# Transformer layer on eight cores: weight folds moved in the attention windows, a small fp32 matmul a cycle later and in halves, a product on GpSimd, row tiles every seven units

### What is the reference?

```python
# attention
h = layernorm(x)
q, k, v = (h @ w_qkv + b_qkv)            # split in heads
q = q + (q @ a_q) @ b_q * 2              # LoRA per head, the same for each head
v = v + (v @ a_v) @ b_v * 2
x = x + merge(softmax(q k^T / 8) v) @ w_proj + b_proj
# feed-forward with ternary weights and 8-bit activations
h = layernorm(x)
g = silu(bitlinear(h, w_gate)); u = bitlinear(h, w_up)
x = x + bitlinear(g * u, w_down)
# bitlinear: weights round(w / mean|w|) clipped to -1..1, rows scaled by 127 / max|row| and rounded
```

### What does the change do?

Five things are done. The fold's matmul goes from bank 6, cycle 2, to bank 7, cycle 5, between the first row sums and the second q/k unit, which in those windows runs whole in cycle 6; VectorE adds the fold after the first transpose (`den_lo`). Folds and the sum of weight means begin a window earlier. The fp32 matmul is issued after the scores of cycle 2 instead of at the end of cycle 1, and is split in two column halves. The product with the values (`norm_out`) is done by GpSimd for windows 0 to 27 and by VectorE for 28 to 31. In the feed-forward stage the row tiles come every seven units instead of six, with the reloads put at the units to match.

```diff
-TERN_W0, NA = 16, 32
+TERN_W0, NA = 17, 32
-RELOAD_AT = ((0, 8, 14, 20), (0, 4, 10, 16))
+RELOAD_AT = ((0, 8, 15, 22), (0, 5, 12, 19))
+POOL_W = 28
...
-    FOLD[_r + 1 if _r + 1 < TERN_W0 else _r + 2] = (*FOLD_ORDER[_r // 2], _r % 2)
+    FOLD[_r if _r < TERN_W0 - 1 else _r + 1] = (*FOLD_ORDER[_r // 2], _r % 2)
...
+    def normed(s, w):
+        return at("onp", s, w) if w < POOL_W else at("onm", s, w)
...
 # GpSimd, at the start of window w
+                if 0 < w <= POOL_W:
+                    norm_out(e, s, w - 1)
...
+    def norm_out(e, s, w):
+        j, qw = divmod(w, 4)
+        e.wait_ge(*at("spr", s, w))
+        e.wait_ge(*at("pvc", s, w))
+        mark(e.tensor_tensor(o_fm[:, j, qw * 512:(qw + 1) * 512], pvs[:], dsb[:, 1, :], ALU.mult), "onp", s, w)
...
 # ScalarE and VectorE, feed-forward
-                        ln2_act(e, s, g + 1, n - LN2_FF * (g == 0), 6, 2)
+                        ln2_act(e, s, g + 1, n - LN2_FF * (g == 0), 7, 2)
-                        ln2_dve(e, s, g + 1, n - LN2_FF * (g == 0), 6)
+                        ln2_dve(e, s, g + 1, n - LN2_FF * (g == 0), 7)
...
 # VectorE, window w
+                    pj_at(w, 1)
                     norm_rec(w - 1)
-                    if s == 0 and w in FOLD:
-                        fold_round(*FOLD[w])
-                    if s == 0 and w == TERN_W0:
-                        wmean()
-                    pj_at(w, 1)
                     norm_spread(w - 1)
                     norm_out(w - 1)
...
                 den_lo(w)
+                if s == 0 and w in FOLD:
+                    fold_round(*FOLD[w])
+                if s == 0 and w == TERN_W0 - 1:
+                    wmean()
                 weights(w, 1)
...
 # TensorE
-                    if s == 0 and w in FOLD:
-                        e.wait_ge(*at("fold", *FOLD[w]))
-                    elif s == 0 and w == TERN_W0:
-                        e.wait_ge(*at("wmean", "m"))
-                    else:
-                        e.wait_ge(*at("rec", s, w - 1))
+                    e.wait_ge(*at("rec", s, w - 1))
...
-                mark(e.matmul(PS[:, 6, 0:16], quad[:].rearrange("p a b c -> p (a b c)"), dnx[:], start=True, stop=True),
+                mark(halves(6, slice(0, 16), quad[:].rearrange("p a b c -> p (a b c)"), dnx[:], True, True),
                      "dmm", s, w)
...
             def qk_b(w, c):
                 j, qw = divmod(w, 4)
-                if j + 1 < NP:
+                if s == 0 and (w in FOLD or w == TERN_W0 - 1):
+                    if c == 5:
+                        e.wait_ge(*at("dlo", s, w))
+                        if w in FOLD:
+                            fold_mm(*FOLD[w])
...
+                    elif j + 1 < NP:
+                        e.wait_ge(*(at("fold", *FOLD[w]) if w in FOLD else at("wmean", "m")))
+                        qk_half(j + 1, 2 * qw + 1, 0, 8)
+                elif j + 1 < NP:
...
                     qk_a(w, 1)
                     extra(w, 1)
+                elif c == 2:
                     if w > 0:
                         den_mm(w - 1)
-                elif c == 2:
-                    bank6(w)
                     qk_a(w, 2)
```

More of the change, by code:

```diff
@@ L50 @@
 NWS, NWQ = 4, 2
-TERN_W0, NA = 16, 32
+TERN_W0, NA = 17, 32
 def sums(w):
-    return range(3 * w, 3 * w + 3) if w < TERN_W0 else range(0)
+    return range(3 * w, 3 * w + 3) if w < TERN_W0 - 1 else range(0)
 def terns(w):
-    n = lambda v: min(NA, (v * NA + 12) // 13)
+    n = lambda v: min(NA, (v * NA + 11) // 12)
     return range(n(w - TERN_W0), n(w - TERN_W0 + 1)) if w >= TERN_W0 else range(0)
@@ L91 @@
 FOLD_ORDER = (("q", 2), ("p", 0), ("q", 3), ("p", 1), ("q", 4), ("p", 2), ("q", 5),
-              ("p", 3), ("q", 6), ("q", 7), ("p", 4), ("p", 5), ("p", 6), ("p", 7))
+              ("p", 3), ("q", 6), ("p", 4), ("q", 7), ("p", 5), ("p", 6), ("p", 7))
 FOLD = {}
 for _r in range(28):
-    FOLD[_r + 1 if _r + 1 < TERN_W0 else _r + 2] = (*FOLD_ORDER[_r // 2], _r % 2)
+    FOLD[_r if _r < TERN_W0 - 1 else _r + 1] = (*FOLD_ORDER[_r // 2], _r % 2)
 FOLD_IN = {v[:2]: w for w, v in FOLD.items() if v[2] == 0}
 WF_PREV = {("q", 2): ("q", 0), ("q", 3): ("q", 2), ("q", 4): ("q", 3), ("q", 5): ("q", 4), ("q", 6): ("q", 5),
-           ("q", 7): ("q", 6), ("p", 4): ("q", 7), ("p", 6): ("p", 4), ("p", 7): ("p", 6),
-           ("p", 0): ("q", 1), ("p", 1): ("p", 0), ("p", 2): ("p", 1), ("p", 3): ("p", 2), ("p", 5): ("q", 7)}
-WF_BUF = {("q", 1): "p", ("p", 4): "q", ("p", 5): "r", ("p", 6): "q", ("p", 7): "q"}
+           ("q", 7): ("q", 6), ("p", 6): ("q", 7), ("p", 7): ("p", 6), ("p", 5): ("q", 7),
+           ("p", 0): ("q", 1), ("p", 1): ("p", 0), ("p", 2): ("p", 1), ("p", 3): ("p", 2), ("p", 4): ("p", 3)}
+WF_BUF = {("q", 1): "p", ("p", 5): "r", ("p", 6): "q", ("p", 7): "q"}
 def build_once(cfg, known):
@@ L228, in build_once @@
         setup lodp fmm fold stat rstd xn tr xcp vmm vev qkm qke
-        sc ex den pvd pvc dlo dcp dad dmm rec spr onm wred wsum wmean wtn
+        sc ex den pvd pvc dlo dcp dad dmm rec spr onm onp wred wsum wmean wtn
         pj bpa pres st2 rs2 xn2 qc xq xi xtr xt gsc
@@ L290, in sp @@
             if s == 0:
+                for kind, j in FOLD_ORDER:
+                    if FOLD_IN[kind, j] == 0:
+                        f_load(e, kind, j)
                 for i in range(NWS):
@@ L429, in reload @@
             if ti == GT:
-                e.wait_ge(*at("onm", s, NWIN - 1))
+                e.wait_ge(*normed(s, NWIN - 1))
             else:
@@ L468, in pool @@
                     q_store(e, j)
+                for kind, j in FOLD_ORDER:
+                    if FOLD_IN[kind, j] == 0:
+                        t_load(e, j)
                 landed(e.dma_start(out=bpb[:], in_=BPB), "bp_in", 0)
@@ L718, in fold_round @@
                 e.wait_ge(*at("wf_" + buf, kind, j))
-                mark(e.tensor_tensor(dst, PS[:, 6, :], wfs[buf][:, hs_], ALU.add), "fold", kind, j, rnd)
+                mark(e.tensor_tensor(dst, PS[:, 7, :], wfs[buf][:, hs_], ALU.add), "fold", kind, j, rnd)
             def qk0_evict(w):
@@ L754, in values @@
                 if w >= 1:
-                    e.wait_ge(*at("onm", s, w - 1))
+                    e.wait_ge(*normed(s, w - 1))
                 mark(e.tensor_copy(pvs[:], PS[:, 6, :]), "pvc", s, w)
@@ L793, in norm_out @@
                 j, qw = divmod(w, 4)
+                if w < POOL_W:
+                    return
                 e.wait_ge(*at("spr", s, w))
@@ L822, in wmean @@
                 e.wait_ge(*at("lodp", "wsum"))
-                mark(e.tensor_scalar(cl(c_wm, 3), PS[:, 6, 0:3], 1.0 / (4096 * 1024), 1e-5,
+                mark(e.tensor_scalar(cl(c_wm, 3), PS[:, 7, 0:3], 1.0 / (4096 * 1024), 1e-5,
                                      ALU.mult, ALU.max), "wmean", "m")
@@ L1143, in fold_mm @@
                     for x in range(4):
-                        m = halves(6, slice(x * 128, (x + 1) * 128),
+                        m = halves(7, slice(x * 128, (x + 1) * 128),
                                    wts[:, j % 2, (4 * rnd + x) * 128:(4 * rnd + x + 1) * 128], Dq[:], True, True)
@@ L1147, in fold_mm @@
                     e.wait_ge(*at(f"wp{j % 2}", j))
-                    m = halves(6, slice(0, 512), Dp[:], wp[:, j, rnd * 512:(rnd + 1) * 512], True, True)
+                    m = halves(7, slice(0, 512), Dp[:], wp[:, j, rnd * 512:(rnd + 1) * 512], True, True)
                 mark(m, "fmm", kind, j, rnd)
@@ L1229, in qk_b @@
                 j, qw = divmod(w, 4)
-                if j + 1 < NP:
+                if s == 0 and (w in FOLD or w == TERN_W0 - 1):
[3 more added lines that the diff above has]
+                            fold_mm(*FOLD[w])
+                        else:
+                            e.wait_ge(*at("wsum", 0))
+                            mark(e.matmul(PS[:, 7, 0:3], onef[:], cl(c_ws, 3), start=True, stop=True), "lodp", "wsum")
+                    elif j + 1 < NP:
+                        e.wait_ge(*(at("fold", *FOLD[w]) if w in FOLD else at("wmean", "m")))
+                        qk_half(j + 1, 2 * qw + 1, 0, 8)
+                elif j + 1 < NP:
                     if c == 5:
@@ L1233, in qk_b @@
                     qk_half(j + 1, 2 * qw + 1, 4 * c - 20, 4 * c - 16)
[L1235 to L1243, removed]
             def extra(w, c):
@@ L1294, in pe @@
                             e.wait_ge(*at("xt", s, XT0_AT[w, 6]))
+                        elif s == 0 and w in FOLD:
+                            e.wait_ge(*at("fold", *FOLD[w]))
                         else:
@@ L1376, in proj @@
         if x % 8 == 0:
-            e.wait_ge(*at("onm", s, 28 + x // 8))
+            e.wait_ge(*normed(s, 28 + x // 8))
         if x == 0:
```

### What does the profiler show before the change?

How to read it: one execution, slowest core, us unless ns; L and a number is a source line. 1 busy time by engine, 2 the same in 40 slices (tenths; PEclk the granted TensorE clock), 3 DMA queues, 4 the chain that set the end, 5 groups by cost and what they waited for, 6 DMA issues and landing times.

```text
span 2784.1 us, 52276 instructions; the slowest of 8 cores (2773.3 to 2784.1 us)
## 1 busy us (share of the span) xinstructions
PE 2645.8 (95%) x18036; PEld 1174.8 (42%) x18069; DVE 1490.0 (54%) x2574; ACT 1506.8 (54%) x1796; POOL 165.2 (6%) x181
## 2 busy tenths in 40 slices
PE   5999999988889999999999999999899999999999
PEld 2433333333344444444444333333344444444444
DVE  5677766656657637356453333333566572753541
ACT  2499998984534415223321999999833341431330
POOL 0000001013021000000000000000210200000000
PEclk9999999999999999999999999999999999999999
DMA  8477768766973332442561000000542433232223
GB/s 197 131 220 227 225 214 224 228 180 189 254 216 104 119 106 101 132 94 80 167 176 48 9 9 9 9 9 2 152 122 90 137 121 99 98 126 88 91 95 117
DMA packets 100807, 349.23 MB, mean 125 GB/s; under 512 B 10192, under 2 KB 14288, under 8 KB 85968
## 3 DMA queue, kind: packets, MB, share of 16 engines
q1 hardware_dynamic: 74944, 282.44, 31.9%
q0 software_dynamic: 25616, 63.45, 9.9%
HBM read 308.10 MB, written 50.33 MB: 129 GB/s over the span
## 4 chain that ended last, share of the span: by engine, by line
PE 81%; DVE 7%; DMA 4%; issue 4%; ACT 2%; DVEq 0%; POOL 0%; ACTq 0%; SPq 0%; POOLq 0%
PE ps_all L1329 27%; PE ps_all L1459 15%; PE ps_all L1208 8%; PE ps_all L1172 8%; PE ps_all L1076 7%; PE ps_all L1184 5%; PE ps_all L1089 3%; PE ps_all L1396 3%; PE ps_all L1433 2%; DMA rl<-s_x 2%; DVE dsb L770 2%; PE ps_all L1096 1%; ACT exps L571 1%; DMA wv<-w_v 1%; PE ps_all L1193 1%
## 5 line engine op out<-in xcount | busy, mean ns | idle before, releaser
L571 ACT ACTIVATE exps<-ps_all 128x1024 bf16<-128x1024 f32 x1024 | 961.2, 1048 | 159.4 <-PE ps_all L1208 157.3
L1329 PE MATMUL ps_all<-gus,xi_fm 128*128 128x512 fp8e4 x4096 | 922.2, 380 | 16.8 <-DVE hbuf L902 16.8
L591 ACT ACTIVATE silu<-ps_all,col 128x512 f32<-128x512 f32 x256 | 175.8, 687 | 764.3 <-PE ps_all L1329 764.0
L1329 PEld LDWEIGHTS ps_all<-gus,xi_fm 128*128 128x128 bf16 x4096 | 392.4, 98 | 460.8 <-issue 27.4
L1459 PE MATMUL ps_all<-ds,hi_fm 128*128 128x512 fp8e4 x2048 | 453.2, 380 | 2.3 <-DVE hi_fm L1048 2.3
L1208 PE MATMUL ps_all<-qk 64*128 64x512 bf16 x2048 | 320.5, 384 | 13.6 <-ACT exps L571 9.6
L1172 PE MATMUL ps_all<-exps,v_tm 128*32 128x512 bf16 (+1 forms) x3072 | 319.8, 390 | 6.2 <-DVE wp L719 4.4
L1459 PEld LDWEIGHTS ps_all<-ds,hi_fm 128*128 128x128 bf16 x2048 | 198.5, 98 | 234.9 <-issue 7.4
L902 DVE SCALAR_TENSOR_TENSOR hbuf<-ps_all,col,silu 128x512 bf16<-128x512 f32 x256 | 191.7, 749 | 109.7 <-ACT silu L591 108.3
L1076 PE MATMUL ps_all<-xn_fm,wqk 128*64 128x512 bf16 x1792 | 234.2, 381 | 9.7 <-DVE dsb L770 9.1
L667 ACT ACTIVATE hqt<-hbuf,col 128x512 f32<-128x512 bf16 x256 | 202.5, 803 | 68.4 <-DVE hq L1036 68.4
(11 more groups left out here) (106 smaller groups left out, 1756.8 us busy)
## 6 DMA issues: line engine op xcount, KB each, us to landing
wst<-w_ffn SPq DMA_DIRECT2D x80, 1024.0 KB, 6.7
gus<-s_g SPq DMA_DIRECT2D x64, 512.0 KB, 4.4
gus<-s_u SPq DMA_DIRECT2D x64, 512.0 KB, 5.3
ds<-s_d SPq DMA_DIRECT2D x128, 256.0 KB, 3.1
xs<-x SPq DMA_DIRECT2D x32, 512.0 KB, 5.6
xr<-x SPq DMA_DIRECT2D x32, 512.0 KB, 4.8
s_x<-xr POOLq DMA_DIRECT2D x32, 512.0 KB, 5.4
rl<-s_x SPq DMA_DIRECT2D x32, 512.0 KB, 6.0
```

Source lines behind the costliest of these rows:

```text
L571: mark(e.activation(ex_tile(n), PS[:, 2 * (n % 3):2 * (n % 3) + 2, :], AF.Exp, scale=ASCALE), "ex", s, n)
L591: mark(e.activation(silu[:, n % 2, :], PS[:, 2 * (n % 2), :], AF.Silu, scale=cl(c_gs + (g % 2) * GT + k)), "si", s, g, n)
L1329: m = e.matmul(PS[:, 2 * (n % 2) + u, :], xi_fm[:, g % 2, cc, k * 128:(k + 1) * 128], gus[:, fw % 2, u, cc * 512:(cc + 1) * 512], start=cc ...
```

### What were the times without the change?

| | before |
|---|---|
| median of 3 runs | 2785.62 us (2783.89 to 2786.54) |
| the profiled execution, its own time | 2785.63 us |
| its span, slowest core (all cores 2773.3 to 2784.1) | 2784.1 us |
| TensorE matmuls busy | 2645.8 us (95%) |
| VectorE busy | 1490.0 us (54%) |
| ScalarE busy | 1506.8 us (54%) |
| GpSimd busy | 165.2 us (6%) |
| granted TensorE clock, mean | 0.991 |

### Faster or slower?

Change in run time: -1.6%.

The kernel after takes 2741.58 us, median of 4 runs (2740.31 to 2744.88), against 2785.31 us before: a ratio of 0.9839, 95% interval 0.9815 to 0.9863, or 43.7 us less. I had forecast 2767 us and a range of 2750 to 2786 us.

The account below looks back on a forecast made before the run. TensorE was taken to bound the kernel in both attention and both feed-forward stages. 2785.6 - 16 (attention waits) - 9 (feed-forward) + 6 (halved matmul) = 2767 us, range 2750 to 2786 us.

Parts of the forecast that it names:

- the price of the halved fp32 matmul: Small fp32 matmul split in column halves: four weight loads of 188 ns instead of two, counted as 6 us lost.
- Waits of the attention parts: TensorE's waits for folded weights, q/k eviction and small matmul should go: together 18.8 us, counted as 16 us gained.
- The strongest way to a slower kernel: All four fp32 loads cost their full 188 ns, 24 us more; waits give back only 15 us: about 2795 us; slower 0.08.
- The small matmul a cycle later: In attention windows, issuing the small fp32 matmul a cycle later removes the 5.1 us of waits before it.
- The product on GpSimd adds nothing: Normalising product on GpSimd takes about 1.2 us, is needed by nothing for most of a window, so adds no time.
- New waits from the full q/k unit in cycle 6: All sixteen q/k matmuls in the sixth cycle may give ScalarE or the last row sums a small new wait.
- The feed-forward stage: First sequence: a seventh unit between row tiles gives each reload one more unit, against VectorE's 20.9 us wait; 9 us gained.

### Why was the prediction right in direction and too small?

**The main cause of the 43.7 us is that, in the first sequence's windows with a fold, TensorE's row sums no longer wait for VectorE's first q/k eviction of the window, since the fold and the normalising product have left VectorE's queue ahead of it.** The cycle with that wait, from its scores to the next ones, took 2.24 us before and takes 1.52 us (means over 27 windows on each of cores 4, 6 and 7): 0.72 us, or 20 us in 28 windows, of the 25.0 us by which that attention part fell (533.1 to 508.1 us on these cores). With the folds' new place alone the part fell to 514.6 us; with the product moved to GpSimd alone it fell to 517.4. The two overlap, since both make the same eviction come in time. Of the rest, the small fp32 matmul in halves is worth 11.8 us over both attention parts and the seventh unit between row tiles 7 to 10 us.

I had forecast 10 us for the attention parts and 32.1 us came. **The step of the prediction that failed is the price of the halved fp32 matmul:** 6 us lost were forecast and 11.8 us gained were measured, 17.8 of the 22.1 us of difference. The other 4.3 us are the waits: with the small matmul whole and the rest of the change in place, the two parts took 20.3 us less than before, for 16 us counted.

- *Waits of the attention parts, counted as 16 us from the list of waits, which gives TensorE's idle time by what ended it.* The mechanism was right, and the net of 20.3 us came near by luck, because two terms in it were each too small. The list shows idle between modelled busy spans, and leaves out gaps of less than some 0.15 us. A 512-column matmul is written down with about 380 ns, while in these groups one starts every 55 to 135 ns; so a quarter of a microsecond or more of every wait lies under the last matmul's span and counts as busy. In a fold window before, the row sums began 0.95 us after the value products, where 0.44 us is enough, and 0.33 us of the difference of 0.51 was listed. The value products began 2.11 us after the scores, where 1.43 us is enough; 0.21 us of the difference is the fold's own matmul, and of the other 0.47 us nothing was listed in that window on core 4. Moving the folds alone gave 18.5 us where the fold's waits of 6.2 us and the 7.5 us before the row sums, together 13.7 us, were all that the list had. TensorE's busy time fell by 28.1 us on the same core with more instructions, part of it such hidden waits. The Trainium skill (Perfetto Trace Analysis, Identifying the Most-Contended Engine) says that the busy share of matmuls is no good measure of how close TensorE is to its peak, because pipelined instructions look smaller in the trace. This case agrees that busy time is no measure, but here the spans look larger than what an instruction costs, 380 ns for one started every 55 to 135 ns.
- *The small fp32 matmul in halves, counted as 6 us lost, because four weight loads of 188 ns stand for two.* Wrong in sign, and the term with the largest error. Made whole again, the kernel's attention parts took 5.2 and 6.6 us more, so the halves gain 11.8 us. The loads have 136 ns and the slot of the whole thing is 0.14 us, for 0.33 us whole. This step of the prediction priced an instruction by its duration, where only the distance to the next start counts.
- *The strongest way to a slower kernel, 24 us for four full loads, about 2795 us.* It didn't occur, for the same reason.
- *The small matmul a cycle later.* Counted only as the removal of its 5.1 us of waits for the copied values. With the halves back in cycle 1 the parts took 3.4 and 5.1 us more, together 8.5, of which 6.7 us stand in the list of core 4 as waits for the copied values.
- *The product on GpSimd adds nothing.* That it would take about 1.2 us and be needed by nobody for most of a window was right (median 1274 ns, no waiter in the trace). But it was more than a part of the 7.5 us: with the small matmul later, the eviction would be late in every window of both sequences. With the product back on VectorE the kernel lost 10.7 and 18.8 us, and its ratio to before was 0.9960. The later matmul and the product on GpSimd need each other.
- *New waits from the full q/k unit in cycle 6.* I kept 2.8 us for them. Far too little: with the folds moved alone, cycles 5 and 6 took 0.73 us more than before, with 0.23 us of idle for an exponential in the window looked at. Without the fold's own 0.21 us that is 0.52 us, or 15 us in 28 windows. The fold's leaving the value products' bank gave about as much in cycle 2 (0.71 us, its own 0.21 us among them), so that half of the move came out even, and the 18.5 us net are the eviction's.
- *The feed-forward stage, counted as 9 us.* Right. It gave 9.6 us over five cores (7.1 us on cores 4, 6 and 7), and putting six units back cost 8.3 us.

### What carries over to other kernels?

Count a wait of TensorE from start to start: compare the distance between two groups in a window that waits with the same distance in one that doesn't, since idle time in the list can show a half or nothing of it. Follow that distance through the whole window, since what one cycle gains another can give back. Price an instruction added between others likewise by the slot it takes, not by its duration. And where several engines' results meet one after the other (matmul, reciprocal, spread, eviction, row sums), moving the first link later and taking a link out belong together; here one without the other made the second stage 11.7 us slower than it had been.

### What was not expected of the hardware?

ScalarE now leaves almost no room in plain attention windows. In the second sequence, core 4, between 1600 and 1720 us (busy us and instructions of TensorE, its loads, VectorE, ScalarE, GpSimd; clock; DMA):

```profile
1600.00:1720.00 120.00, 117.84 (x1188) 46.00 (x1184) 37.26 (x66) 118.20 (x129) 11.26 (x10) 1.00 0.05 10
```

ScalarE is busy for 118.20 of 120 us, where before, in the same stretch on the same core, it was 116.58. The 27 intervals from the second to the 29th reciprocal of that sequence took 404.5 us, or 14.98 us a window, for 414.8, or 15.36 us. The scores of the fifth cycle have begun to wait for exponentials there: that cycle takes 2.20 us for 2.13 us in the mean, which is 2 us over the sequence. That the second sequence gained only 6.5 us has another main reason: it has no folds, and its row sums had waited only 0.10 us a window. With ScalarE idle for 1.80 of 120 us, little more is to be had from TensorE's side in these windows.

An fp32 load of 64 columns took 136 ns in the median and one of 128 columns 189 ns, and the 16-column matmul in four halved parts took 0.14 us from its start to the next unit's.

The GpSimd product of 512 fp32 elements took 1.27 us, and while it ran beside VectorE in 56 windows no stage grew longer: with it alone the second attention part was 3.0 us shorter.
